# A cell of attention nodes: keys and values each by one projection of joined weights, small jobs moved to other steps and engines

**Profiler page.** One profiled execution on the slowest core, in us unless ns is written; L12 is line 12 of the kernel. 1 busy time (PEld: TensorE's weight loads), 2 busy tenths in 40 slices (PEclk: granted clock), 3 DMA queues, 4 the chain that ended last, 5 costly groups with the idle time before them and its releaser, 6 DMA issues.

```text
span 3546.0 us, 51595 instructions
## 1 busy us (share of the span) xinstructions
PE 3269.8 (92%) x19120; PEld 1317.5 (37%) x19120; DVE 2841.6 (80%) x5080; ACT 2363.7 (67%) x4539; POOL 148.4 (4%) x402
## 2 busy tenths in 40 slices
PE   7977999999999999999999999999956999999996
PEld 3543333333333333333333333333323333333334
DVE  4247988888888888888888888899746799999945
ACT  2321777777777777777777777777840577777782
POOL 3400000000000000000000000000000000000000
PEclk7565999999999999999999999999976799999997
DMA  0013222222222212122222222111013000010000
GB/s 21 1 33 55 44 42 44 42 46 42 44 39 38 43 33 36 31 44 42 44 41 46 42 44 41 21 27 27 13 37 93 18 16 22 16 22 16 16 2 12
DMA packets 92817, 118.30 MB, mean 33 GB/s; under 512 B 18291, under 2 KB 52595, under 8 KB 91926
## 3 DMA queue, kind: packets, MB, share of 16 engines
q1 hardware_dynamic: 92566, 115.00, 16.5%
HBM read 82.97 MB, written 31.99 MB: 32 GB/s over the span
## 4 chain that ended last, share of the span: by engine, by line
PE 84%; DVE 8%; ACT 3%; DMA 3%; SPq 1%; issue 1%; POOL 0%; DVEq 0%; ACTq 0%
PE ps L1163 28%; PE ps L1131 21%; PE ps L1147 20%; PE ps L1097 4%; DVE row_max L1524 4%; PE ps L1008 2%; ACT big L911 2%; SPq L459 1%; DMA kst<-parts_k 1%; PE ps L1085 1%; PE ps L996 1%; PE ps L1028 1%; PE ps L1102 1%; ACT ob L852 1%; DVE parts L1575 1%
## 5 line engine op out<-in xcount | busy, mean ns | idle before, releaser
L1524 DVE TENSOR_REDUCE row_max<-ps 128x1 f32<-128x512 f32 x4096 | 2547.1, 683 | 315.4 <-PE ps L1131 265.2
L911 ACT ACTIVATE big<-ps 128x512 f32<-128x512 f32 x4096 | 2122.0, 601 | 559.9 <-PE ps L1147 552.6
L1131 PE MATMUL ps<-kst,qst 51*128 51x512 f32 (+1 forms) x4096 | 1533.0, 462 | 61.2 <-DMA kst<-parts_k 55.8
L1147 PE MATMUL ps<-qst,kst 51*128 51x512 f32 (+1 forms) x4096 | 1290.6, 430 | 84.4 <-DVE parts L1575 40.6
L1163 PE MATMUL ps<-big,vst 128*17 128x512 f32 x8192 | 1088.9, 604 | 11.2 <-ACT big L911 11.2
L1147 PEld LDWEIGHTS ps<-qst,kst 51*128 51x128 f32 (+1 forms) x4096 | 681.3, 186 | 992.1 <-DVE row_max L1524 602.1
L1131 PEld LDWEIGHTS ps<-kst,qst 51*128 51x128 f32 (+1 forms) x4096 | 698.7, 190 | 460.6 <-ACT big L911 313.7
L1163 PEld LDWEIGHTS ps<-big,vst 128*17 128x17 f32 x8192 | 135.9, 95 | 271.4 <-ACT big L911 142.6
L819 ACT ACTIVATE ob<-ps 12x512 f32<-12x512 f32 x64 | 37.7, 589 | 152.7 <-PE ps L1118 152.7
L670 POOL TENSOR_TENSOR max_parts<-neg_max,zeros 128x16 bf16<-128x16 f32 x64 | 13.9, 217 | 2965.3 <-DVE neg_max L1529 2844.1
L1462 DVE TENSOR_REDUCE big<-ps 128x4 f32<-128x512 f32 x64 | 41.2, 686 | 117.7 <-PE ps L997 117.7
(11 more groups left out here) (177 smaller groups left out, 1216.5 us busy)
## 6 DMA issues: line engine op xcount, KB each, us to landing
qst<-parts_q SPq DMA_DIRECT2D x288, 128.0 KB
kst<-parts_k SPq DMA_DIRECT2D x176, 128.0 KB, 4.9
parts_q<-parts SPq DMA_DIRECT2D x28, 512.0 KB, 2.8
parts_k<-parts SPq DMA_DIRECT2D x20, 512.0 KB, 2.7
qst<-parts_q SPq DMA_DIRECT2D x128, 64.0 KB
parts_k<-big SPq DMA_DIRECT2D x8, 512.0 KB, 7.3
qst<-nothing SPq DMA_DIRECT2D x128, 24.0 KB
qst<-rows_sent SPq DMA_DIRECT2D x128, 24.0 KB
```

The source lines that it names most:

```text
L911: act.activation(probs[:, n % 8, :], turn_bank(TURN_OF["score", n]), ACT.Exp, scale=float(dims[kind]) ** -0.5).then_inc(S["exp_done"], 1)
L1131: pe.matmul(turn_bank(TURN_OF["max", j]), qst[rows_at, q0:q0 + P], kst[rows_at, k0:k0 + BLK], start=True, stop=True).then_inc(S["tile_read ...
L1147: pe.matmul(turn_bank(TURN_OF["score", n]), kst[rows_at, k0:k0 + P], qst[rows_at, q0:q0 + BLK], start=True, stop=True).then_inc(S["st_read ...
L1524: dve.tensor_reduce(row_max[:, g % 2, to:to + 1], turn_bank(TURN_OF["max", j]), AX.X, ALU.max) \
```

**Timings so far.**

| what | value |
|---|---|
| time, median of 3 runs | 3551.74 us (3547.9 to 3562.28) |
| time of the profiled execution | 3547.82 us |
| its span | 3546.0 us |
| busy PE (TensorE matmul) | 3269.8 us, 92% |
| busy DVE (VectorE) | 2841.6 us, 80% |
| busy ACT (ScalarE) | 2363.7 us, 67% |
| busy POOL (GpSimd) | 148.4 us, 4% |
| chain that ended last | PE 84%, DVE 8%, ACT 3%, DMA 3% |

**Task.**

```python
nodes = {-1: inputs}
lind = 0
for c in range(NUM_NOD):
    nsrc = min(c + 1, MAX_PREV)
    snode = c - nsrc
    eq, ek, ev = (lind + nsrc - 1, lind, lind + nsrc // 2)
    in_q, in_k, in_v = (c - 1, snode, snode + nsrc // 2)
    q = ew[c, 0] * (nodes[in_q] @ We[eq] + be[eq])
    k = ew[c, 1] * (nodes[in_k] @ We[ek] + be[ek])
    v = ew[c, 2] * (nodes[in_v] @ We[ev] + be[ev])
    o = _mha(q, k, v, Wq[c], Wk[c], Wv[c], Wo[c])   # softmax((q Wq)(k Wk)^T / 4) (v Wv), 8 heads, then Wo
    nodes[c] = act_w[c] * o + q
    lind += nsrc
```

**Change tried.** The edge weights and the projection weights of keys and of values are multiplied once per node (jobs wt and wc), with the gate and the bias worked in, so that a block of keys or of values is one projection (k, v) of the source node. The bias of the values is added when the output is turned. Jobs lie at other steps, always even ones, four apart for the most part; the keys of the next node are made in the first three bodies of a node. The first edge of the queries is made by ScalarE in place of VectorE. For the split of queries and keys ScalarE copies the whole product out of the bank into a buffer (t_tmp) and takes the high part from there, and Pool subtracts in place of VectorE. PV still takes one quad every second step, now one step later in parity and one quad later, with twelve tiles of probabilities kept in place of eight.

```diff
-ROWS_STEP = 23
+ROWS_STEP, FOLD_STEP = 24, 6
+KEPT = 12
...
-                self.jobs[i, 3] = ("fold", node, b)
+                self.jobs[i, FOLD_STEP] = ("fold", node, b)
...
-            self.jobs[0, 7] = ("turn",) + self.block_before
-            self.jobs[0, 13] = ("out",) + self.block_before
+            self.jobs[0, 14] = ("turn",) + self.block_before
+            self.jobs[0, 18] = ("out",) + self.block_before
         if self.block_after[0] < NODES:
-            self.jobs[0, 5] = ("q1",) + self.block_after
-            self.jobs[0, 9] = ("q2",) + self.block_after
-        if c + 1 < NODES:
-            self.jobs[0, 11] = ("k1", c + 1, b)
-            self.jobs[0, 15] = ("k2", c + 1, b)
+            self.jobs[0, 2] = ("q1",) + self.block_after
+            self.jobs[0, 10] = ("q2",) + self.block_after
+        if b == 0 and c + 1 < NODES:
+            self.jobs[0, 22] = ("wt", c + 1, 0)
+            self.jobs[0, 30] = ("wc", c + 1, 0)
         if (c, b) == (1, 0):
-            self.jobs[0, 17] = ("v1", 1, NBLK - 1)
-            self.jobs[0, 21] = ("v2", 1, NBLK - 1)
+            self.jobs[0, 26] = ("v", 1, NBLK - 1)
+        if c + 1 < NODES and b < NBLK - 1:
+            self.jobs[1, 10] = ("k", c + 1, b + (b > 0))
+        if c + 1 < NODES and b == 0:
+            self.jobs[1, 14] = ("k", c + 1, 1)
         if c == 0 and b or 1 <= c < NODES - 1:
-            self.jobs[1, 9] = ("v1", c + 1, b - (c == 0))
-            self.jobs[1, 15] = ("v2", c + 1, b - (c == 0))
+            self.jobs[1, 18] = ("v", c + 1, b - (c == 0))
...
+            def next_keys(node, b, split):
+
+                sp.wait_ge(S["nas_k_in"], KEYS_IN["nas"] * (2 + NBLK * (node - 1) + b))
+                sp.wait_ge(S["parts_ready"], split + 1)
+                send_parts("k", split)
+                stage_keys("nas", node, b * KEYS, 0)
...
+        def low_part(whole, split):
+            pool.wait_ge(S["high_ready"], split + 1)
+            pool.tensor_tensor(parts[:, 1, :], whole, parts[:, 0, :], ALU.subtract).then_inc(S["parts_ready"], 1)
...
+                act.activation(o_chan, job_bank(job), ACT.Identity, bias=joined[:, node % 2, 1, D:D + 1]) \
+                    .then_inc(S["job_read_act"], 1)
...
+        def whole_part(job, bias=None):
+
+            split = SPLIT[job]
             act.wait_ge(S["job_full"], job + 1)
-            need(act, S["parts_sent"], 16 * SPLIT[job])
-            act.activation(parts[:, 0, :].bitcast(F32R), job_bank(job), ACT.Copy).then_inc(S["high_ready"], 1)
-
-        def rot_high(split):
-
-            act.wait_ge(S["rot_sum_done"], split - rot_split0 + 1)
+            need(act, S["parts_ready"], split)
+            if bias is None:
+                act.activation(t_tmp[:, :], job_bank(job), ACT.Copy).then_inc(S["job_read_act"], 1)
+            else:
+                act.activation(t_tmp[:, :], job_bank(job), ACT.Identity, bias=bias).then_inc(S["job_read_act"], 1)
+
+        def high_part(job, whole):
+
+            split = SPLIT[job]
+            if whole is rot_sum:
+                act.wait_ge(S["rot_sum_done"], split - rot_split0 + 1)
+            else:
+                wait_read(act, job)
             need(act, S["parts_sent"], 16 * split)
-            act.activation(parts[:, 0, :].bitcast(F32R), rot_sum, ACT.Copy).then_inc(S["rot_high_ready"], 1)
-
-        def edge(e, job):
+            act.activation(parts[:, 0, :].bitcast(F32R), whole, ACT.Copy).then_inc(S["high_ready"], 1)
...
+        def first_edge(node, b, job):
...
+            at = node_col(node, b)
+            act.activation(nodes[:, at:at + BLK], job_bank(job), ACT.Identity, bias=col[:, EB + node:EB + node + 1],
+                           scale=col[:, EW + 3 * node:EW + 3 * node + 1]).then_inc(S["job_read_act"], 1)
+
+        def joined_copy(node, bank):
+
+            for i in range(2):
+                gate = EW + 3 * node + 1 + i
+                last = act.activation(joined[:, node % 2, i, :], bank[:, i * (D + 1):(i + 1) * (D + 1)], ACT.Copy,
+                                      scale=col[:, gate:gate + 1])
+            return last
...
-                            need(act, S["pv_done"], n // 4 - 1)
-                        act.activation(probs[:, n % 8, :], turn_bank(TURN_OF["score", n]), ACT.Exp,
+                            need(act, S["pv_done"], (n - KEPT) // 4 + 1)
+                        act.activation(probs[:, n % KEPT, :], turn_bank(TURN_OF["score", n]), ACT.Exp,
                                        scale=float(dims[kind]) ** -0.5).then_inc(S["exp_done"], 1)
+                        name, node, b = x.jobs.get((i, s), (None, None, None))
+                        if name:
+                            job = JOB[x, (i, s)]
                         if k:
+                            if kind == "nas" and name in ("q2", "k"):
+                                high_part(job, t_tmp[:, :])
...
-                        if s == 1 and g not in (0, ROT_GROUP):
+                        if s == 2 and g not in (0, ROT_GROUP):
...
+                        if kind == "nas" and name == "q1":
+                            first_edge(node, b, job)
+                        if kind == "nas" and name == "q2":
+                            whole_part(job)
+                        if name == "k":
+                            whole_part(job, joined[:, node % 2, 0, D:D + 1])
+                        if name == "wt":
+                            act.wait_ge(S["job_full"], job + 1)
+                            act.activation(edges_turned[:, :], job_bank(job)[:, 0:2 * D], ACT.Copy) \
+                                .then_inc(S["job_read_act"], 1)
+                        if name == "wc":
+                            act.wait_ge(S["job_full"], job + 1)
+                            joined_copy(node, job_bank(job)).then_inc(S["job_read_act"], 1)
+                        if name == "v":
+                            cell_values(node, b, job)
...
+        def turn_edges(bank):
+
+            pe.transpose(bank[:, 0:D], w_k[:, 0, :], ident[:, :])
+            return pe.transpose(bank[:, D:2 * D], w_v[:, 0, :], ident[:, :])
+
+        def join_weights(node, bank):
+
+            for i, (w, e) in enumerate(((w_k, "ek"), (w_v, "ev"))):
+                at, be = i * (D + 1), BE + NODE[node][e]
+                pe.matmul(bank[:, at:at + D], edges_turned[:, i * D:(i + 1) * D], w[:, 1, :], start=True, stop=True)
+                last = pe.matmul(bank[:, at + D:at + D + 1], w[:, 1, :], col[:, be:be + 1], start=True, stop=True)
+            return last
...
-                            pe.wait_ge(S["nas_k_in"], KEYS_IN[kind] * (1 + NBLK * (x.node + 1)))
-                    if kind == "nas" and ahead % (GROUP * 2 * NBLK) == 8 and ahead < end_of(g):
-                        pe.wait_ge(S["nas_k_in"], KEYS_IN[kind] * (2 + NBLK * (x.node + 1)))
-                    if kind == "nas" and x.b == 0 and i == 0 and x.node and s == 3:
-
-                        wait_read(pe, job_named("v2", x.node, NBLK - 1 - (x.node == 1)))
-                    if kind == "nas" and (x.node, x.b, i, s) == (1, 0, 0, 27):
-                        wait_read(pe, job_named("v2", 1, NBLK - 1))
+                            pe.wait_ge(S["nas_k_in"], KEYS_IN[kind] * (2 + NBLK * (x.node + 1)))
...
-                    if s % 2 == 1 and (s > 1 or g not in (0, ROT_GROUP)):
-                        pv_quad(kind, n // 4 - 1)
+                    if s % 2 == 0 and (s > 2 or g not in (0, ROT_GROUP)):
+                        pv_quad(kind, n // 4 - 2)
...
-                        if name == "k1":
+                        if name == "wt":
                             pe.wait_ge(S["k_weights_in"], 32 * (node + 1))
+                            pe.wait_ge(S["v_weights_in"], 32 * (node + 1))
+                            turn_edges(start_job(job)).then_inc(S["job_full"], 1)
+                        if name == "wc":
+                            wait_read(pe, JOB[x, (0, 22)])
+                            join_weights(node, start_job(job)).then_inc(S["job_full"], 1)
+                        if name in ("k", "v") and b == 0:
+                            wait_read(pe, job_named("wc", node, 0))
+                        if name == "k":
                             at = node_col(NODE[node]["k"], b)
-                            project(w_k[:, 0, :], nodes[:, at:at + BLK], job)
-                        if name == "k2":
-                            wait_read(pe, JOB[x, (0, 11)])
-                            project(w_k[:, 1, :], t_tmp[:, :], job)
-                        if name == "v1":
-                            pe.wait_ge(S["v_weights_in"], 32 * (node + 1))
+                            project(joined[:, node % 2, 0, 0:D], nodes[:, at:at + BLK], job)
+                        if name == "v":
                             if NODE[node]["v"] == 0:
                                 wait_read(pe, job_named("out", 0, b))
                             at = node_col(NODE[node]["v"], b)
```

(144 more changed lines are left out.)

81 lines of the change are left out of this document (34 added, 47 removed).

**Effect.** Run time went down by 0.9%.

The changed kernel takes 3519.59 us (median of 8 runs, 3509.98 to 3537.31) where the kernel before takes 3553.82 us beside it (median of 8): the ratio is 0.991, with a 95% interval of 0.9885 to 0.9934. It is faster by 0.9%, about a third of what was forecast, and it lies outside the range.

A forecast was written before the change was run, and what follows sets the result against it. TensorE was taken to set the pace in the cell's bodies. Gains of 39, 41, 56 and 5 us less losses of 17, 8 and 5 gave 111 us, so 3440 us, range 3400 to 3490.

The forecast's parts named there:

- TensorE sets the pace, so what leaves its stream leaves the span: In the 20 bodies preparing a next node, 265.2 of 315.4 us of VectorE's idle before maxima end with a TensorE tile.
- First projections of keys and values, 45.0 us less 6 for the joining: In the cell's bodies, 22.5 us each of first projections leave TensorE; joining adds an estimated 6 us, so 39 is gained.
- The wait for the low part's bank, 40.6 us: TensorE's wait for the bank VectorE frees goes, since ScalarE empties it by one copy right behind the product; 41 us gained.
- The wait at the fold: TensorE's wait at the fold, 39.0 us, was forecast to stay.
- The wait for keys, 55.8 us to be gained: The wait for the next node's keys goes: their last block is made a whole body earlier, covering its transfer; 56 us gained.
- The start of the cell, 5 us: At the start of the cell, eight fewer projections may give 5 us.
- The queries' longer way, 8 us: The queries' path to memory grows by a copy and a Pool subtraction while its consumer comes earlier; perhaps 8 us lost.
- ScalarE's copies and high parts holding score banks, 17 us: In each of 43 splits, ScalarE's whole copy and high part beside two exponentials hold score banks 0.4 us; 17 us lost.
- two key jobs on one buffer, 5 us: Two key jobs four steps apart on one buffer cost some 5 us.
- The strongest way to the other side: ScalarE waiting in its stream blocks exponentials in 43 splits by 4 us, 172 lost against 141 gained; near 3583 us. Slower: 0.03.
- The likeliest case and its range: For the whole kernel, a gain of 111 us to 3440 us, range 3400 to 3490; faster 0.93, same 0.04, slower 0.03.

**Why the prediction missed: late queries and a wait put in the wrong place.**

**Main cause.** The change freed TensorE of products and of a bank wait, but the block's queries then came too late: TensorE waited for them 23 times, 40.2 us in all, and its granted clock fell to 1.2 GHz in 13 stretches that begin at those waits. With the queries' second projection four steps earlier, in exchange with the fold of the group before, and nothing else altered, the waits and the half-clock stretches both vanished from the cell. 46 of its 48 groups (all but the first and the last) took 2112.2 us in place of 2165.3, and the kernel 3477 us in place of 3520 (0.979 of the kernel before, 0.9747 to 0.9832, against 0.991 for the change). The other large part of the miss is a gain that was not there to be had: 55.8 us were booked for waits for keys that lie at two starts and stayed (61.0 us); those that the change did remove came to 4.7 us.

**TensorE sets the pace, so what leaves its stream leaves the span: right in the main.** Once the queries were in time, the 46 groups were 68.6 us shorter than before (2180.8 to 2112.2). VectorE, with 40 us less work, only waited more for TensorE (333.5 us in place of 265.2).

**First projections of keys and values, 45.0 us less 6 for the joining: right in kind.** The rows of those products are gone. The rows for transposing and joining sum to about 14 us busy for all six nodes, with the first at the start; the first group of a node in the bodies grew by about 1.4 us over its neighbours (48.4 against 47.0 us with the queries in time), 7 us for five.

**The wait for the low part's bank, 40.6 us: right.** It is not among TensorE's waits any more. With the queries alone split on the old route, 21.7 us of it came back. The wait at the fold, which was to stay, stayed (39.0 us before, 38.6 after).

**The wait for keys, 55.8 us to be gained: wrong.** This step misread where the wait lies. The sum over the span was taken for the changes of node; it is two starts with two waits each, 26.0 us at the start of the cell and 29.8 at the start of the rotated attention, where the change makes no keys earlier. After it the wait is 61.0 us. The waits at the five changes of node are another row, 0.9 to 1.1 us each and 4.7 us in all, and they are gone; the gain was there in kind, at a twelfth of its price. The count of 4 where the cell has five changes of node was the sign, and the same view by stretches would have shown it. Nor is the last block of keys made a whole body earlier: it is 37 steps earlier, where a body has 64.

**The start of the cell, 5 us: mis-sized.** The first score tile comes at 333.4 us in place of 335.4, 2.0 us earlier.

**The queries' longer way, 8 us: mis-sized, the dearest step within the bodies.** Both halves were named, a longer way and an earlier use, but the slack was not measured. Before, TensorE reached the use 10.2 us after the last transfer was issued in the block that was read; after, 3.7 us. The waits alone were five times the price (40.2 us), and the clock was left out: together they cost 53.1 us over the 46 groups, which hold 36.5 us of the waits. The wait and the clock can't be parted exactly; in blocks without a fall of the clock the wait of about 1.3 us costs about 1.1 us (48.1 against 47.0 us), in blocks with one the loss is 2.3 to 6.7 us.

The split's new route has a part in whether they wait: with ScalarE's high part and VectorE's subtraction straight from the bank for the queries alone, the waits for queries fell to 2.9 us, one stretch of half clock was left of 13, the 46 groups took 2128.3 us, and the kernel 3494 us (0.9868 of the kernel before, 0.9804 to 0.9932), although the bank wait came back. That bank wait also gives the transfer 0.9 us, so the share of the route alone is not shown. One piece of the route is the subtraction, 1281 ns on Pool where VectorE took 681. The Trainium skill's "GPSIMD Engine Reference", section "Engine selection", calls Pool about twice as slow as VectorE for elementwise work on two inputs; these rows agree, at 1.9 times.

**The clock: not in the prediction.** That it goes with the wait and not with the lighter load is shown from the other side: the kernel before, with all its products and only the sending of its queries held up, waited 62.5 us for them, ran 150.2 us of the 46 groups at half clock (none as it was), and took 3674 us (1.0365 of its own time, 1.0321 to 1.0408). The Trainium skill's "TensorE: Matmul & The Clock Gate", section "HAM oscillation — how this bites in real kernels", tells of a loop in which each wait for a transfer puts the engine back to half clock; here it was 13 of 23 waits, and none of the 43 waits of 0.9 us in the kernel before.

**ScalarE's copies and high parts holding score banks, 17 us, and two key jobs on one buffer, 5 us: not seen as waits.** No wait of TensorE for those copies shows in the rows (the copy with a bias took 689 ns, not the 779 assumed). The strongest way to the other side, ScalarE blocking its exponentials by 4 us in every split, did not come: TensorE's waits for exponentials ahead of PV fell from 11.2 us to 1.8. In the 46 groups with the queries in time, TensorE's waits fell by about 45 us (75.8 to 31.0; of them the bank's 38.7, the keys' 4.7 and PV's 1.2). By estimate its busy time there should fall by some 33 us (38 first projections at 1.1 us each, less two thirds of the 14 us of joining), but it fell by 23 (2100.7 to 2077.7). What filled the other 10 us was not tried.

**The likeliest case and its range: too low.** Without the keys' 56 us and with the queries at 53 in place of 8, the same sum leaves a gain of 10 us against 34 measured. With the 22 us of stalls that did not show as waits put at nothing it would leave 32, but some 10 us did go missing in TensorE's busy time, so that match would be in part luck. Between the two profiled executions the gain is 21 us (3546.0 to 3525.1), 15.5 of it in the 46 groups. The range left no room for a misread row.

**What to carry to other kernels.**

Before a wait is booked as a gain, ask where in the span it stands: a sum over the span with a small count can belong to a start that the change doesn't touch. When work is taken out ahead of a consumer of a transfer, the consumer comes sooner, so measure the slack between landing and use first, and start the producer earlier by what was taken out. On an engine that is nearly always busy, price a short new wait at more than its length if its clock falls after it.

**What the runs showed of the hardware that was not expected.**

In the changed kernel waits of TensorE of 1.2 to 3.9 us, amid work that is otherwise dense, went with half clock for 3.4 to 10.2 us in 13 of 23 cases, and not in the other ten; it began between 2.0 us before and 1.1 us after the end of the wait. Which of the shorter waits went with it differs: one of 1.37 us did, one of 1.43 us did not. Also the half clock around the start of the rotated attention varied: from 2500 to 2830 us it averaged 0.59 of full clock in one profiled execution (the queries earlier), 0.75 to 0.76 in three others (the kernel before, the change, and the change with the queries split on the old route); no run here tells why.
